# Attention steps issued inside the tail of the stage before, and the final norm inside the last feed-forward

## The edit

Each engine issues the first four (GpSimd, VectorE and ScalarE in layer 0: three) attention steps between the last steps of the stage in front, through a second function handed to `seq_steps`. The steps that TensorE runs there have waits of their own for the banks that the stage in front still uses, and the transposes of x for the first tile go to bank 1 in place of 2. The loops over the two layers are unrolled. The final norm of each sequence is taken in the feed-forward steps of layer 1: VectorE takes mean and variance, GpSimd the root (`pow`), ScalarE scales, GpSimd adds, and the store is issued. With it go the bn_stats in layer 0's feed-forward and the weight loads and the split behind layer 1.

```diff
-def seq_steps(eng, lag, body):
+def seq_steps(eng, lag, body, beside):
     for s in range(lag + 1):
         body(s, s)
     with eng.Fori(lag + 1, SEQS) as s:
         body(s, None)
-    for s in range(SEQS, SEQS + lag):
-        body(s, s)
+    for s in range(SEQS, SEQS + max(lag, TAIL)):
+        if s < SEQS + lag:
+            body(s, s)
+        if s < SEQS + TAIL:
+            beside(s - SEQS)
...
-def tile_steps(eng, layer, lag, body):
+def tile_steps(eng, layer, begun, lag, body):
-    for j in range(TILES + 1):
+    for j in range(begun, TILES + 1):
         body(Tile(layer, 0, j))
...
# GpSimd
-            with pool.Fori(0, DEPTH) as l:
...
+            seq_steps(pool, 4, ret, lambda k: step(Tile(0, 0, k - 1)) if k else None)
+            for l in range(DEPTH):
+                tile_steps(pool, l, BEGUN[l], 3, step)
                 def ffn(s, n):
+                    if on(n, 0):
+                        normalise(s, n)
+                    if l + 1 == DEPTH:
+                        if on(n, 6):
+                            r = s - 6
+                            pool.wait_ge(e_scaled, r + 1)
+                            nc.gpsimd.tensor_tensor(seq_rows(x1, r), seq_rows(x1, r), seq_rows(xf, r), ALU.add).then_inc(e_sum, 1)
+                        if on(n, 4):
+                            r = s - 4
+                            pool.wait_ge(e_mv, r + 1)
+                            nc.gpsimd.tensor_tensor(e_v[:, :], mv[:, 0, :, 1], eps_t[:, :], ALU.add)
+                            nc.gpsimd.tensor_tensor(e_nm[:, :], mv[:, 0, :, 0], minus_one[:, :], ALU.mult).then_inc(e_var, 1)
+                            pool.wait_ge(e_var, r + 1)
+                            if past(n, 5):
+                                pool.wait_ge(e_scaled, r)
+                            nc.gpsimd.tensor_tensor(e_rstd[:, :], e_v[:, :], minus_half[:, :], ALU.pow).then_inc(e_root, 1)
+                            pool.wait_ge(e_root, r + 1)
+                            nc.gpsimd.tensor_tensor(e_nb[:, :], e_nm[:, :], e_rstd[:, :], ALU.mult).then_inc(e_scal, 1)
...
                     if n == 3:
                         pool.wait_ge(norm_ready, 2 * l + 2)
+                        if l + 1 < DEPTH:
+                            split_wqkv(l + 2)
...
-                split_wqkv(l + 2)
...
+                seq_steps(pool, 6 if l + 1 == DEPTH else 3, ffn, lambda k: step(Tile(l + 1, 0, k)) if l + 1 < DEPTH else None)
...
# ScalarE
+            def beside(k):
+                if k == 1:
+                    step(Tile(0, 0, 0))
+                if k == 2:
+                    act.wait_ge(bf16_ready, 3)
+                    squares(Tile(0, 0, 0))
+                if k == 3:
+                    nc.scalar.preload_act_table_set("natural_log_exp_and_others")
+                    step(Tile(0, 0, 1), False)
+                    step(Tile(0, 0, 2))
+            seq_steps(act, 4, ret, beside)
...
+                def whole(s, n):
+                    if n is None or n < SEQS + 2:
+                        ffn(s, n)
+                    if l + 1 == DEPTH and on(n, 5):
+                        r = s - 5
+                        act.wait_ge(e_scal, r + 1)
+                        for i in range(TILES):
+                            rows = xf[:, r * TILES + i, :]
+                            last = nc.scalar.activation(rows, rows, ACT.Identity, bias=e_nb[:, i:i + 1], scale=e_rstd[:, i:i + 1])
+                        last.then_inc(e_scaled, 1)
+                def beside(k):
+                    if l + 1 < DEPTH:
+                        if k == 1:
+                            nc.scalar.preload_act_table_set("natural_log_exp_and_others")
+                        step(Tile(l + 1, 0, k))
+                seq_steps(act, 5 if l + 1 == DEPTH else 2, whole, beside)
...
# VectorE
+            def beside(k):
+                if k == 0:
+                    dve.wait_ge(tables_in, 16 * N_TABLES)
...
+                    rotation(0)
+                if k == 1:
+                    step(Tile(0, 0, 0))
+                if k == 2:
+                    dve.wait_ge(ret_o_done, SEQS)
+                    step(Tile(0, 0, 1), rest=False)
+                if k == 3:
+                    step(Tile(0, 0, 1), front=False)
+                    step(Tile(0, 0, 2))
...
-                    if on(n, 4):
+                    if l + 1 == DEPTH and on(n, 4):
+                        r = s - 4
                         dve.wait_ge(stream, SEQS + g - 3)
-                        take_wait()
-                        for i in range(TILES):
-                            last = nc.vector.bn_stats(e_stats[:, (s - 4) * TILES + i, :], xf[:, (s - 4) * TILES + i, :])
-                        last.then_inc(e_st, 1)
+                        if past(n, 5):
+                            take_wait()
+                            dve.wait_ge(e_scal, r)
+                        spread(0, lambda i: xf[:, r * TILES + i, :], e_st, r).then_inc(e_mv, 1)
...
+                seq_steps(dve, 4, ffn, lambda k: step(Tile(l + 1, 0, k)) if l + 1 < DEPTH else None)
...
# TensorE
             def step(t):
                 d, b, h, o = t.back(2), t.back(1), t.back(3), t.back(4)
+                if t.at(1):
+                    pe.wait_ge(wqkv_lo, t.layer + 1)
+                    if t.layer:
+                        pe.wait_ge(gelu_done, CH * SEQS * t.layer)
+                        pe.wait_ge(u_ready, CH * SEQS * t.layer)
...
+                if t.at(2):
+                    if t.layer:
+                        pe.wait_ge(stream, SEQS * (t.layer + 1))
                     else:
+                        pe.wait_ge(decayed, SEQS)
+                        pe.wait_ge(on_ready, SEQS)
...
+            def beside(k):
+                if k == 0:
+                    pe.wait_ge(tables_in, 16 * N_TABLES)
+                    pe.wait_ge(bf16_ready, 3)
+                else:
+                    step(Tile(0, 0, k - 1))
+            seq_steps(pe, 4, ret, beside)
+            for l in range(DEPTH):
+                tile_steps(pe, l, BEGUN[l], 4, step)
...
+                seq_steps(pe, 3, ffn, lambda k: step(Tile(l + 1, 0, k)) if l + 1 < DEPTH else None)
```

More of the change, by code:

```diff
@@ L33 @@
 NEWTON_STEPS = 3 + 3 * NEWTON
-E_GROUP = 4
+TAIL = 4
+BEGUN = (3, TAIL)
 WAITS = 16
@@ L385, in split_wqkv, with step @@
                                         ALU.subtract).then_inc(wqkv_lo, 1)
+            def step(t):
+                b, e = t.back(1), t.back(2)
+                if b.there():
+                    pool.wait_ge(rotated, b.done())
+                    if b.back(1).there():
+                        pool.wait_ge(qkT_done, b.back(1).done(2))
+                    nc.gpsimd.tensor_tensor(qk_sum[:, :, :], qk_c[:, :, :], qk_s[:, :, :], ALU.add).then_inc(summed, 1)
+                    pool.wait_ge(summed, b.done())
+                    pool.wait_ge(rn_ready, b.done())
+                    for w in range(2):
+                        part = qk_sum[:, w, :].rearrange("p (h d) -> p h d", d=DH)
+                        nc.gpsimd.tensor_tensor(part, part, rn[:, w * HEADS:(w + 1) * HEADS].unsqueeze(2).to_broadcast(
+                            [P, HEADS, DH]), ALU.mult).then_inc(qk_ready, 1)
+                if e.there():
+                    for a in range(2):
+                        pool.wait_ge(rsum_ready, 2 * e.done() - 1 + a)
+                        part = prob[:, a * PAIRS:(a + 1) * PAIRS, :]
+                        nc.gpsimd.tensor_tensor(part, part, rsum[:, a * PAIRS:(a + 1) * PAIRS].unsqueeze(2).to_broadcast(
+                            [P, PAIRS, P]), ALU.mult).then_inc(pn_ready, 1)
             def ret(s, n):
@@ L508, in normalise, with exponentials @@
                 return last
+            def exponentials(t, a):
+                act.wait_ge(smax_done, 2 * t.done() - 1 + a)
+                if t.back(1).there():
+                    act.wait_ge(pT_done, 2 * t.back(1).done() - 1 + a)
+                for i in range(PAIRS):
+                    j = a * PAIRS + i
+                    last = nc.scalar.activation(prob[:, j, :], ps[:, 3 + a, i * P:(i + 1) * P], ACT.Exp,
+                                                bias=smax[:, j:j + 1], accum_out=psum_p[:, j:j + 1])
+                last.then_inc(p_ready, 1)
@@ new lines, in fetch_pT, with squares @@
+            def fetch_pT(t, a):
+                act.wait_ge(pT_done, 2 * t.done() - 1 + a)
+                if t.back(1).there():
+                    act.wait_ge(pv_done, t.back(1).done())
+                nc.scalar.activation(pT[:, a * PAIRS:(a + 1) * PAIRS, :], ps[:, 5 + a, :].rearrange("p (h q) -> p h q", q=P),
+                                     ACT.Copy).then_inc(pT_in, 1)
+            def squares(b):
+                if b.back(1).there():
+                    act.wait_ge(ss_raw, b.back(1).done())
+                for w in range(2):
+                    act.wait_ge(qk_done, 2 * b.done() - 1 + w)
```

(190 more changed lines are left out.)

465 lines of the change are left out of this document (165 added, 300 removed).

## What the kernel has to compute

```python
# x: 16 sequences of 512 tokens, 128 features, f32
x = x + layernorm(retention(layernorm(x)))          # one head of 128, scores times a decay mask
x = x + layernorm(ffn(layernorm(x)))

def ffn(x):                                          # two layers
    for l in range(2):
        h = shift_token(x)                           # features 64..127 come from the token before
        q, k, v = split(h @ wqkv[l])                 # 8 heads of 64
        q, k = rotary(l2norm(q) * qs[l], l2norm(k) * ks[l])
        x = x + local_attention(q, k, v) @ wo[l]     # windows of 64, each sees itself and the one before
        h = layernorm(shift_token(x)) * lg[l] + lb[l]
        a, g = split(h @ w1[l] + b1[l])              # 341 each
        x = x + (a * gelu(g)) @ w2[l] + b2[l]
    return x
```

## Baseline

| | us |
|---|---|
| time, median of 3 runs | 1524.63 (1522.12 to 1527.64) |
| time of the profiled execution | 1531.66 |
| its span in the trace | 1529.5 |
| busy: TensorE matmul / weight load | 1400.4 / 1118.3 |
| busy: ScalarE / VectorE / GpSimd | 1232.2 / 1144.8 / 974.1 |
| mean granted TensorE clock | 0.962 |

### Its profile

The page is one execution under the profiler, slowest core; times in us unless marked ns, Lnnn a source line. Parts: engine busy times, 40 slices in busy tenths (PEclk is TensorE's granted clock), DMA queues, the critical chain, the costliest instruction groups (busy, mean ns, idle before and its releaser), DMA issues.

```text
span 1529.5 us, 45784 instructions
## 1 busy us (share of the span) xinstructions
PE 1400.4 (92%) x15032; PEld 1118.3 (73%) x15032; DVE 1144.8 (75%) x3398; ACT 1232.2 (81%) x3950; POOL 974.1 (64%) x781
## 2 busy tenths in 40 slices
PE   7996999999999999979996999999999999979980
PEld 5774677777777777768884777777777777768870
DVE  4775788888888888874554888888888888855567
ACT  4776799999999999976552999999999999956643
POOL 4441787877878778862221787788887878842313
PEclk9998899999999999999996999999999999989995
DMA  5100211111111111110001111111111111110003
GB/s 157 35 0 4 57 39 31 41 34 40 32 38 41 34 31 41 39 41 1 0 0 36 33 42 34 37 35 38 41 34 31 41 38 38 32 34 1 0 0 110
DMA packets 49031, 53.20 MB, mean 35 GB/s; under 512 B 6124, under 2 KB 33488, under 8 KB 48976
## 3 DMA queue, kind: packets, MB, share of 16 engines
q1 hardware_dynamic: 45280, 48.65, 12.3%
q10 hardware_dynamic: 3696, 3.88, 0.9%
HBM read 10.56 MB, written 4.19 MB: 10 GB/s over the span
## 4 chain that ended last, share of the span: by engine, by line
PE 66%; ACT 21%; issue 7%; DVE 4%; POOL 1%; ACTq 1%; DVEq 0%; DMA 0%; POOLq 0%
ACT prob L560 13%; PE ps L1189 9%; PE ps L1073 9%; PE ps L1107 9%; PE ps L1085 7%; PE ps L1220 6%; PE ps L1129 5%; PE ps L1138 4%; PE ps L1169 4%; ACT kT L591 3%; ACT sq L582 3%; PE ps L1017 2%; PE ps L998 2%; ACT va L597 2%; PE ps L1099 2%
## 5 line engine op out<-in xcount | busy, mean ns | idle before, releaser
L560 ACT ACTIVATE prob<-ps,smax 128x128 f32<-128x128 f32 x1024 | 365.5, 391 | 4.4 <-DVE smax L834 4.4
L840 DVE TENSOR_TENSOR sT<-ps,tab 128x512 f32<-128x512 f32 x512 | 326.1, 678 | 50.7 <-ACT sq L582 50.1
L414 POOL TENSOR_TENSOR qk_sum<-sT 128x1024 f32<-128x1024 f32 x128 | 302.2, 2361 | 86.6 <-DVE sT L840 86.6
L1073 PE MATMUL ps<-wqkv_hl,hT 128*128 128x512 f32 x1152 | 337.4, 420 | 12.9 <-DVE hT L869 8.0
L425 POOL TENSOR_TENSOR prob<-prob,rsum 128x512 f32<-128x512 f32 x256 | 266.3, 1041 | 112.5 <-DVE rsum L826 112.5
L419 POOL TENSOR_TENSOR qk_sum<-qk_sum,rn 128x512 f32<-128x512 f32 x256 | 261.7, 1043 | 70.6 <-DVE rn L883 65.4
L560 ACT ACTIVATION_READ_ACCUMULATOR prob<-ps,smax 128x1 f32 x1024 | 238.0, 232 | 0.0
L1073 PEld LDWEIGHTS ps<-wqkv_hl,hT 128*128 128x128 f32 x1152 | 202.6, 194 | 45.0 <-DVE hT L869 8.8
L834 DVE TENSOR_REDUCE smax<-ps 128x4 f32<-128x512 f32 x256 | 174.9, 683 | 52.3 <-PE ps L1107 50.4
L569 ACT ACTIVATE pT<-ps 128x512 f32<-128x512 f32 x256 | 160.2, 626 | 49.1 <-PE ps L1085 49.1
L1085 PE MATMUL ps<-id_f,prob 128*128 128x128 f32 x1024 | 166.0, 286 | 1.5 <-POOL prob L425 0.9
(11 more groups left out here) (139 smaller groups left out, 2526.9 us busy)
## 6 DMA issues: line engine op xcount, KB each, us to landing
vb<-va SPq DMA_DIRECT2D x224, 128.0 KB, 2.2
xpair<-xf SPq DMA_DIRECT2D x64, 128.0 KB, 2.0
x<-in_x_dram SPq DMA_DIRECT2D x16, 256.0 KB, 2.7
out_dram<-x SPq DMA_DIRECT2D x16, 256.0 KB, 2.9
wqkv_s<-in_wqkv_dram ACTq DMA_DIRECT2D x2, 768.0 KB, 4.2
wqkv_s<-in_wqkv_dram SPq DMA_DIRECT2D x1, 768.0 KB, 5.9
w_s<-in_w_dram ACTq DMA_DIRECT2D x2, 341.0 KB
rot_s<-in_rot_dram SPq DMA_DIRECT2D x1, 512.0 KB, 7.6
```

What stands on the lines that cost most here:

```text
L414: nc.gpsimd.tensor_tensor(qk_sum[:, :, :], qk_c[:, :, :], qk_s[:, :, :], ALU.add).then_inc(summed, 1)
L560: last = nc.scalar.activation(prob[:, j, :], ps[:, 3 + a, i * P:(i + 1) * P], ACT.Exp, bias=smax[:, j:j + 1], accum_out=psum_p[:, j:j + 1])
L840: return nc.vector.tensor_tensor(dst[:, w, :].rearrange("p a (h d) -> p a h d", d=DH)[:, :, :, to:to + n], ps[:, w, :].rearrange("p a (h d ...
L1073: last = mm(ps[:, w, :], hT[:, x_part, c:c + P].bitcast(F32R), wqkv_hl[:, w_part, w * INNER:(w + 1) * INNER].bitcast(F32R), start=(x_part ...
```

## A guess before measuring

Hand-overs were taken as bound by waiting, the feed-forward by TensorE at 7.3 us a sequence. 22 + 12 + 4 - 5 + 2 = 35 us off 1524.6 gave about 1490 us, within 1476 to 1504.

## On the chip

The kernel now needs 2.3% less time.

| | before | after |
|---|---|---|
| time, median of 4 runs, us | 1525.64 (1522.12 to 1527.64) | 1489.68 (1488.07 to 1491.8) |
| time of the profiled execution, us | 1531.66 | 1488.89 |
| its span, us | 1529.5 | 1487.0 |
| mean granted TensorE clock | 0.962 | 0.975 |

The ratio after to before is 0.977, 95% interval 0.974 to 0.979: 36 us less.

What follows compares the result with a forecast made beforehand.

Steps and rivals of the forecast that it cites:

- the end of the program: Behind layer 1's last residual sum: only the last sequence's norm left, about 7 us in place of 29.2, removing 22 us.
- Layer 0 to layer 1: Hand-over between the layers: TensorE's first projection begins near 811 us in place of 823.6, removing 12 us.
- Retention to layer 0: Hand-over into layer 0: first projection some 10 us earlier, but VectorE rotates before the last sequence's statistics; counted 4 us gained.
- The charge on the feed-forward: Layer 1's feed-forward: GpSimd's added sum and four small operations per sequence cost 5 us in all.
- The weight split that went from layer 1: Layer 1's feed-forward: the useless weight split goes, which gives back 2 us.
- The slower case: All sixteen sequences lose some 2.2 us behind GpSimd and interleaved steps hold back stage tails: 1538 us; slower given 0.04.

## Review

### Why the prediction was right

The forecast was 1490 us and the time came out at 1489.7 us. The direction and the size hold, but the sum came out by terms that were wrong in opposite senses: one hand-over that lost where it was to gain, against a loop that was left out and an end that gave more than counted.

**The main cause: the end of the program.** What lay behind the last residual sum shrank from 34.7 to 10.2 us of the trace, since only the last sequence's norm, sum and store are left there. With the final norm alone put back, the kernel took 1512.9 us against 1524.4 for the kernel before on that chip, a ratio of 0.9918 where the changed kernel has 0.9754; the difference, 0.0164 of 1525 us, is 25 us of the 36. The forecast had 22 for the end, counted up to the last of the sixteen sums, and left out the wait for the stores, which is 2.1 us shorter too. The 25 us already contain what GpSimd's work costs the feed-forward; the forecast for both together was 22 - 5 = 17.

**Layer 0 to layer 1: 12 us forecast, 11 by the timed runs** (1499.2 us with attention of layer 1 issued again only behind the feed-forward). In the traces the interleaving itself shortens the stretch from the last gated product to the first transposes of q and k by 5.4 us, from 15.5 to 10.1; the rest of the 11 lies where the granted clock differed between the two executions, and that it follows from this part is not shown. The mechanism is the one described: TensorE's first projection of layer 1 begins 0.3 us after the last product that it has to wait for, where it stood 13.5 us behind it, and the last feed-forward product falls into the time in which VectorE rotates.

**Retention to layer 0: the step that failed.** The forecast had it gain 4 us, since the first projection could begin some 10 us earlier; it lost. With only this part put back into the old order the kernel took 1482.1 us, against 1487.8 for the changed kernel beside it. I had followed the first projection, which does begin 6.2 us earlier, and had charged nothing to the stage that is still running. VectorE made its bf16 copies and the rotary tables ahead of retention's last statistics, and TensorE, with retention work of its own still to do, stood idle for 3.42 us until the copies were done; retention's last product began at 137.7 us in place of 132.5 (136.0 in an execution whose granted clock did not fall behind that wait). Everything that waits for the last sequence moved with it, ScalarE's table load included, and the transposes of q and k began at 159.8 us (158.2) in place of 157.1. With the copies, the tables and the waits for them moved later, and nothing else, retention's last product began at 132.0, the transposes at 154.2, and the kernel took 1481.8 us. So the loss lay in that placement. The rival reason was that ScalarE's order of work, with the last norm and the table load ahead of the logarithm, sets the start; that order is the same in both kernels. How much the hand-over loses is open: 5.7 us by the timed runs, 0.6 to 2.7 in the traces up to the transposes. Mended, it brings the transposes 3.3 us ahead of the old order in the traces (154.2 against 157.5), near the 4 that were forecast, but nothing that the timed runs resolve (1481.8 us with it, 1482.1 without it).

**A term that was missing: the loop over layers.** The diff writes the two layers out, and the sum had nothing for it. The kernel before with only that change took 1522.6 us against 1528.7 (ratio 0.9961, 0.9947 to 0.9975): 6 us, about what the first hand-over loses by the timed runs. 2.25 us of it are a wait of VectorE at the loop's second pass that ends with nothing that the profile shows, and that is gone without the loop; 3.3 more are 0.026 to 0.028 us a tile in attention of both layers, and their cause is not shown. The Trainium skill, "Runtime: NRT & Kernel Launch", section "Instruction fetch mechanics", says that a taken branch whose target isn't in the window of pages at hand has to fetch that page before execution goes on; the trace agrees so far as packets of the instruction queues lie around the 2.25 us and none there without the loop, but it does not show that VectorE waited for one.

**The charge on the feed-forward: 5 us forecast, 2 measured.** The worry was that GpSimd holds up VectorE's subtraction in every sequence of layer 1, as the weight split did before (2.86 us for a subtraction of 0.69, and 1.76 us of idle TensorE). In the timeline after, it does so in three sequences only (the subtraction takes 1.20, 1.24 and 1.57 us):

```profile
1396.26 1.04 POOL L484 TENSOR_TENSOR xn<-xn,norm 128x512 f32<-128x512 f32 x1 [0.19 <-POOL xn L482]
1396.28 1.57 DVE L958 TENSOR_TENSOR hnT_hl<-hnT,hnT_hl 128x512 fp32r<-128x512 f32 x1 [2.67 <-ACT hnT_hl L692]
...
1398.56 1.66 PE L1226 MATMUL ps<-hnT_hl,w_hl 128*114 128x512 f32 x6 [0.47 <-DVE u L969]
...
1404.29 0.69 DVE L958 TENSOR_TENSOR hnT_hl<-hnT,hnT_hl 128x512 fp32r<-128x512 f32 x1 [2.68 <-ACT hnT_hl L692]
...
1404.48 1.40 POOL L484 TENSOR_TENSOR xn<-xn,norm 128x512 f32<-128x512 f32 x1 [0.19 <-POOL xn L482]
```

The subtraction that started just behind GpSimd's addition took 1.57 us and TensorE waited 0.47 us behind it. In the next sequence, the eighth, the subtraction started first: it took 0.69 us, as in all that follow, and GpSimd's addition took 1.40 us in place of 1.04. Compared step by step with the kernel that has only the final norm put back, the norm's work in the feed-forward costs 2.0 us in all. The Trainium skill, "SBUF — State Buffer", section "SBUF: two separate sides", has GpSimd and a VectorE operation with two inputs in SBUF share a pair of ports as a lock, held for a whole instruction by whichever started first; the 1.57 us and, the other way round, the 1.40 us agree. The weight split that went from layer 1, 2 us in the forecast, had cost 3.5: from one residual sum to the next the kernel before took 9.46 us beside it and then 8.65, with the granted clock at 0.50 from 1473.3 to 1476.7 us, where the others take 7.3. No run puts it back alone.

The slower case, 1538 us, needed a hold-up in all sixteen sequences; there were three. Its other condition, interleaved steps that hold back the tail of their stage, came true in retention alone by enough to lose.

Put together from runs that each take one part back: 25 + 11 + 6 for the end, the second hand-over and the layers written out, less 6 for the first hand-over, is 36 us, which is what was measured at first; the mean ratio of 0.9754 is 37.5. The parts carry 2 to 5 us of uncertainty each, the weight split is in none of them, and the traces put both hand-overs lower; so that the sum fits this closely is luck, as is the forecast's 0.3 us.

### What to carry to other kernels

Before steps of the next stage are issued inside the tail of the one in front, list what that tail still needs from each engine: set-up work that runs free behind the stage becomes a delay of the stage when it is placed ahead of its last instructions, and an engine's wait for that set-up stops the old stage too. Judge a hand-over by the first instruction that needs the whole new chain, not by the first one that starts. When a diff also writes a loop out, time that alone: it was 6 us of a change of 36.

### What the runs showed of the hardware that I had not expected

- TensorE's clock at the tail differs between executions of one kernel. The last feed-forward product, after 2.70 us of idle TensorE in both, took 2.94 us at a granted clock of 1.00 (2.4 GHz) in one execution and 5.49 us at 0.50, its lower level of 1.2 GHz, in another; that is 2.5 us between two runs of the same program, where the smallest part measured here is 6 us. The lines of the first and the second:

```profile
1473.84 2.94 PE L1257 MATMUL ps<-w_s,u 114*128 114x128 f32 x24 [2.70 <-DVE xf L982]
...
1470.91 5.49 PE L1257 MATMUL ps<-w_s,u 114*128 114x128 f32 x24 [2.70 <-DVE xf L982]
```

- On GpSimd a `pow` over 128x4 takes 1.02 us where an addition or a multiplication of that size takes 0.20.
- The weight split on GpSimd now meets other work of VectorE: two small table products that take 0.48 us together elsewhere took 4.64 us beside a split of 3.61.

```profile
700.47 3.61 POOL L394 TENSOR_TENSOR wqkv_hl<-wqkv_s,wqkv_hl 128x1536 fp32r<-128x1536 f32 x1 [4.86 <-DVE norm L837]
700.64 4.64 DVE L787 TENSOR_TENSOR tab<-rot_s,qks_s 128x128 f32<-128x128 f32 x2
```
